# A spectrum stage cut anew: gates on GpSimd, groups of images normalised in place, a padded inverse transform

## The chip, the cores and the metric

One Trainium2 chip, all 8 cores, one program on each; the cores don't exchange data. The time is that of the slowest core, in microseconds (us) on the device, the median over the runs of a kernel. A core has five engines that work through queues of their own, in order: TensorE (PE, matrix products into PSUM), VectorE (DVE), ScalarE (ACT), GpSimd (POOL) and SyncE (SP, which here issues most of the DMAs). They wait for each other by semaphores.

## The reference, cut to what matters

Two "metaformer" layers on an input `x` of 2 x 32 images of 128x128, fp32. The change lies in the first half of the first layer, `x + conv(layernorm(x))`, and in small tables of its second half:

```python
xa_n = _inorm(xa, norm_g[0], norm_b[0])               # xa: every image, rows normalised
k = _fno_layer(xa_n, wK, wKs, bKs, (H // 2, W // 2))  # 16x16 low modes of a 2-d FFT, 32 heads
q = _fno_layer(xa_n, wQ, wQs, bQs, (H // 2, W // 2))  # and a skip, down-sampled by FFT
v = _fno_layer(xa_n, wV, wVs, bVs, (H, W))
scores = einsum('bhtd,bhsd->bhts', qs, ks) / ...      # over the T = 32 images of a batch
out = einsum('bhts,bhsd->bhtd', softmax(scores), vs)
projd = _fno_layer(out, wP, wPs, bPs, (H, W))         # 32x32 modes back to one channel
attention = _inorm(projd + xa, norm_g[1], norm_b[1])
...                                                   # two more spectral layers ("mixer")
# second half: a spectral state-space filter with 4 experts, weighted by gates
y_soft = softmax((log_weights + gumbel) / TEMPERATURE)
y_hard = one_hot(argmax(y_soft), 4)
weights = y_hard - y_soft + y_soft
out = einsum('btkd,k,kde->bte', U_plus, sigma ** 0.25, M_phi_plus) + ...
```

The kernel works in the spectral domain: the scores are made from the low modes, from a Gram matrix of the down-sampled images and from weights folded beforehand; the mixing over images is done on 64 kept modes `z`, and only then is it transformed back and added to `x`.

## The kernel before, in words

Each core holds the 32 images of one batch as `x` ("acts" in the profile, 128 rows by 32 images by 128 columns, 2 MB) and a second buffer `xa` of that size. It runs stages one after the other; each ends with a barrier over the engines. Within a stage each engine has one Python function that writes its queue in order; nothing reorders it. So the order of the code is the order of the work. Loops go over 8 slots (`NS`) of 4 images (`STEP`): the function `slot(t, u)` of each engine is called for t = 0 to 7, and the engines meet at semaphores within the slots.

`stage_spectrum` (0 to 106 us). SP loads `x` in four quarters, and tables. DVE takes row statistics (L188), with the gates and the two roots of sigma (`mats.gates`) between the second quarter and the third. It normalises rows into `xa` (L420); POOL does so for the last 8 images (L394), and then the weighted sums of the four experts' matrices M (L1929), whose last four loads it issues itself (L1896). `norm_in` (L440) scales one group of four images into one of 4 slots of a ring that lies in `x`; a slot is free when PE has read it and SP's store to `xn_d` has landed. PE transforms rows (L514), ACT copies to `yt` (L491) and weighs one matrix M by a gate (L1913), PE transforms columns (L522 to L525), DVE copies the modes out (L449, L451, L452), ACT the down-sampled part (L495). Between those copies DVE prepares weights (L569, `prepare`), special values and taps. ACT also copies 16 products of the STU filters out of PSUM (L2031). At the end come six small moves of the modes, one store of all spectra (L381), and the Gram product (L532, L468).

`stage_attention` (to 136). Scores, their softmax (shift L826, exponential L849), and the rounding of the spectra for fast products: `round_tables` splits into a high part on ACT (L711, L712) and a low part on POOL (L718). SP then loads the normalised images for the skip (`load_images`).

`stage_mix` (to 218). 16 steps. PE forms spectra of a group of heads (`fill`, L1003), DVE and POOL multiply them (L965, L966, L970, L951), PE sums them over images with the softmax weights (L1012). In steps 0 to 7 PE also mixes the images themselves (the skip), ACT copies them out (L978), SP stores them. The modes `z` are stored to memory after each half and loaded back with other partitions (L937, L679).

`stage_project` (to 266). Per slot ACT spreads `z` (L1298, L1299), PE transforms columns with a 64-row table `icols` (L1340), ACT copies (L1304), PE transforms rows (L1345), DVE adds to `xa` and takes statistics (L1260, L1264). POOL adds the skip (L1285), loaded group by group, and ACT weighs the second half of the M (L1913), whose last four loads come from SP. After slot 5 the first half of the images is normalised in a chain over PE (`moments`), DVE (`fold`, `invert`), POOL and ACT (`find_root`). SP loads `x` again after the last spread (L1240). `stage_mixer` follows, with the same transforms over 128-row tables (L1738, L1755).

## Time and profile before

| | |
|---|---|
| median of 3 runs | 793.12 us (791.58 to 801.06) |
| profiled execution | 791.38 us, span of its slowest core 789.6 us |
| cores | 773.2 to 789.6 us, mean granted clock 0.824 to 0.838 |
| busy, core 3 | PE 72%, DVE 62%, ACT 47%, POOL 25% of the span |
| stages, core 3 | spectrum 106.3, attention 30.5, mix 81, project 48, mixer and the rest 524 us |

The rows further down are of core 3, the slowest. A row of a timeline has the start in us, the length, the engine, the line, the operation with output and inputs, the shapes, and, in brackets, how long the engine had been idle before and what it waited for. A row with xN stands for N instructions in a run. The view of stretches gives busy time of each engine with its number of instructions, then the share of full speed at which TensorE's clock was granted (1.00 is 2.4 GHz, 0.50 is 1.2 GHz), the share of the DMA engines' time, and GB/s.

### The profile page before, as it was taken

The numbers are of one execution on the slowest core, as the hardware profiler recorded it, in microseconds if no ns is written. First come the engines' busy times: TensorE is split into PE (matmuls) and PEld (weight loads), VectorE is DVE, ScalarE is ACT, GpSimd is POOL, SyncE is SP. The second block draws the span as 40 slices with busy tenths as digits, with TensorE's granted clock in tenths as the row PEclk, the third lists the DMA queues.
The fourth block names the chain that finished last, engine by engine and source line by source line (L and its number), as shares of the span: only waits on it lengthen the run. The fifth ranks groups of instructions, "written<-read, shape, count | busy, mean of one in ns | idle before, by whom it ended". The sixth has DMA issues, their size and how long they took to land. (4 is left out here: it accounts for less than half of the span.)

```text
span 789.6 us, 9368 instructions; the slowest of 8 cores (773.2 to 789.6 us)
## 1 busy us (share of the span) xinstructions
PE 570.5 (72%) x2943; PEld 418.8 (53%) x2943; DVE 492.1 (62%) x1293; ACT 372.1 (47%) x812; POOL 198.3 (25%) x360
## 2 busy tenths in 40 slices
PE   0755753797489576874155499999999986799974
PEld 0433521221154454752033389999899975677762
DVE  4876656796425366778661488787788833522168
ACT  1632114342164357771454478887787832221034
POOL 0553055485362434346620000000000000000007
PEclk9987767798855688897555599999999995899958
DMA  7775148127275000000277453534335332100000
GB/s 210 200 250 144 35 89 187 36 61 193 44 184 154 9 1 0 2 1 1 75 185 188 123 168 92 162 94 150 103 91 158 96 68 55 40 1 1 0 1 27
DMA packets 78099, 72.60 MB, mean 92 GB/s; under 512 B 12017, under 2 KB 73329, under 8 KB 76258
## 3 DMA queue, kind: packets, MB, share of 16 engines
q1 hardware_dynamic: 73122, 65.71, 31.3%
q10 hardware_dynamic: 4352, 4.20, 2.0%
q0 software_dynamic: 576, 2.10, 0.9%
q8 instruction: 24, 0.39, 0.2%
q14 instruction: 25, 0.20, 0.1%
HBM read 56.14 MB, written 14.40 MB: 89 GB/s over the span
## 5 line engine op out<-in xcount | busy, mean ns | idle before, releaser
L2286 DVE TENSOR_TENSOR s_w_low<-s_psw,s_w_high 128x288 fp32r<-128x288 f32 (+1 forms) x256 | 106.5, 448 | 19.2 <-ACT s_w_high L2250 18.9
L2250 ACT ACTIVATE s_w_high<-s_psw 128x288 fp32r<-128x288 f32 (+1 forms) x256 | 100.9, 407 | 28.0 <-PE s_psw L154 26.9
L152 PE MATMUL s_psw<-s_t_high,s_x_high 128*128 128x288 f32 (+1 forms) x256 | 76.1, 297 | 18.0 <-DVE s_x_low L2277 17.8
L2270 DVE TENSOR_TENSOR s_t_low<-s_t_low,s_t_high 128x306 fp32r<-128x306 f32 (+1 forms) x128 | 59.2, 463 | 35.4 <-ACT s_t_high L2234 35.3
L153 PE MATMUL s_psw<-s_t_high,s_x_low 128*128 128x288 f32 (+1 forms) x256 | 75.6, 295 | 0.0
L154 PE MATMUL s_psw<-s_t_low,s_x_high 128*128 128x288 f32 (+1 forms) x256 | 75.4, 295 | 0.0
L2234 ACT ACTIVATE s_t_high<-s_t_low 128x306 fp32r<-128x306 f32 (+1 forms) x128 | 57.6, 450 | 26.0 <-DMA s_t_low<-g_d 16.1
L2399 POOL MEMSET stu_me_low<- 128x24 f32 x4 | 0.3, 123 | 265.3 <-POOLq L2127 265.3
L152 PEld LDWEIGHTS s_psw<-s_t_high,s_x_high 128*128 128x128 f32 x256 | 49.1, 192 | 24.9 <-DVE s_t_low L2270 19.7
L153 PEld LDWEIGHTS s_psw<-s_t_high,s_x_low 128*128 128x128 f32 x256 | 49.0, 192 | 5.3
L154 PEld LDWEIGHTS s_psw<-s_t_low,s_x_high 128*128 128x128 f32 x256 | 49.1, 192 | 0.0
L514 PE MATMUL s_psa<-s_rows,acts 128*128 128x256 f32 x64 | 20.9, 486 | 24.6 <-DVE acts L440 24.6
L1467 DVE BATCH_NORM_STATS2 st<-s_f 128x6 f32<-128x128 f32 x96 | 20.4, 277 | 19.3 <-ACT s_f L1633 19.3
L1738 PEld LDWEIGHTS s_psa<-s_rows,s_xg 128*128 128x128 f32 x128 | 19.7, 230 | 23.3 <-ACT s_xg L1657 15.3
L1738 PE MATMUL s_psa<-s_rows,s_xg 128*128 128x128 f32 x128 | 21.3, 321 | 14.5 <-ACT s_xg L1657 9.9
L514 PEld LDWEIGHTS s_psa<-s_rows,acts 128*128 128x128 f32 x64 | 14.8, 242 | 29.9 <-DVE acts L440 24.2
L152 PE MATMUL s_acc<-s_w_high,stu_me_high 128*128 128x512 f32 x72 | 28.5, 396 | 1.6 <-DVE s_w_low L2286 1.6
L154 PE MATMUL s_acc<-s_w_low,stu_me_high 128*128 128x512 f32 x72 | 28.4, 395 | 0.0
L153 PE MATMUL s_acc<-s_w_high,stu_me_low 128*128 128x512 f32 x72 | 28.4, 395 | 0.0
L2682 POOL TENSOR_TENSOR s_part_b<-s_kept,s_g 128x512 f32<-128x512 f32 x2 | 3.0, 1511 | 99.1 <-DVE s_g L2610 99.1
L1012 PE MATMUL s_psz<-s_y,prob_t 128*32 128x512 f32 x160 | 26.7, 665 | 1.4 <-DVE s_y L966 1.1
L1003 PE MATMUL s_psd<-s_d,s_pick 64*128 64x512 f32 x64 | 17.2, 556 | 13.4 <-DMA acts<-xn_d 4.8
(448 smaller groups left out, 1550.7 us busy)
## 6 DMA issues: line engine op xcount, KB each, us to landing
s_t_low<-g_d SPq DMA_DIRECT2D x96, 153.0 KB
s_t_low<-g_d SPq DMA_DIRECT2D x32, 136.0 KB
xt_d<-xa ACTq DMA_DIRECT2D x16, 256.0 KB, 4.4
s_mload<-in_M_phi_plus SPq DMA_DIRECT2D x6, 512.0 KB, 6.6
s_mload<-in_M_phi_minus SPq DMA_DIRECT2D x6, 512.0 KB, 7.4
s_x_low<-xt_d SPq DMA_DIRECT2D x3, 1024.0 KB, 8.2
g_d<-big SPq DMA_DIRECT2D x2, 1120.0 KB, 16.2
acts<-in_x SPq DMA_DIRECT2D x4, 512.0 KB, 8.2
```

Source lines behind the costliest of these rows:

```text
L152: matmul(out, lhs[0], rhs[0], start=start, stop=False)
L153: matmul(out, lhs[1], rhs[0], start=False, stop=False)
L154: return matmul(out, lhs[0], rhs[1], start=False, stop=stop)
L514: mm = pe.matmul(ps_a[:, u, j, :], xn[:, t % SLOTS, j, :], rows[:, :], start=True, stop=True)
L1003: mm = pe.matmul(out[:, h, :], mixing.pick[at:at + 64, oc, :], d[at:at + 64, nh, c, :], start=True, stop=True)
L1012: mm = pe.matmul(psz[at:at + T, nh, :], w[:, oc, :], product(n, j)[:, 512 * h:512 * h + 512], start=(oc == 0 and j < 2), stop=(oc == OCS - ...
L1467: ins = v.bn_stats(st[:, one, :], x[:, one, :])
L1738: mm = pe.matmul(ps_a[:, t % 2, j, :], xg[:, t % 2, j, :], rows[:, :], start=True, stop=True)
L2234: act.activation(tf[0][:, m % RING, 0:width], raw[:, m % RING, 0:width], ACT.Copy).then_inc(t_high, 1)
L2250: act.activation(spread(w[0], n, q, s), bank(n, q, s), ACT.Copy).then_inc(w_high, 1)
L2270: v.tensor_tensor(tf[1][:, m % RING, 0:width], raw[:, m % RING, 0:width], tf[0][:, m % RING, 0:width].bitcast(F32), ALU.subtract).then_inc ...
L2286: v.tensor_tensor(spread(w[1], n, q, s), bank(n, q, s), spread(w[0], n, q, s).bitcast(F32), ALU.subtract)\
```

## The change: what it does

- **Spectrum.** The gates go from DVE to POOL, as some 36 tiny operations (sums and maxima as chains of additions); DVE only inverts their sum, and ACT takes their exponential behind both square roots of the norms. The roots of sigma stay on DVE, now behind the first quarter's statistics. Groups of four images are row-normalised and scaled one by one, in place in `x`, three ahead of PE; the ring and its waits are gone. The filter products get a PSUM bank of their own: four are made at the start, two in each slot. The down-sampled modes share a bank with the others (partitions 64 to 127), and one DVE copy takes both. Weighing, filter copies, stores of spectra and of filters are spread over the slots; three of the six moves go to ACT's queue. Weight preparation moves one slot back.
- **Attention.** The exponential comes before both roundings; a dummy exponential stands ahead of it. The image load is cut into two halves with a semaphore each.
- **Mix.** The skip products move from steps 0 to 7 to steps 2 to 7, 10 and 11; the last two use PSUM bank 0. M is split on POOL in quarters at steps 2, 4, 6, 8. The first half of `z` is stored and loaded back during the second; the second half is divided between SP's and ACT's queues.
- **Project.** `icols` and `z` get 128 rows; the added 64 are zero. `x` is loaded (2 MB) before the fifth skip load instead of at the end. `moments` of the first half comes at the end of PE's slot 5, `fold`, `invert` and the two roots each earlier.

```diff
 @block.sync   # spectrum
+            mats.load_sigma(sp)
             for q in range(4):
                 sp.dma_start(x[:, OWN * q:OWN * q + OWN, :], ...).then_inc(x_loaded[q], 16)
...
+            for s in range(NS + NORMS):
+                if s < NS:
+                    sp.wait_ge(xn_ready, s + 1)
+                    sp.dma_start(a["xn_d"][images(s)].rearrange("i h w -> h i w"), x[:, images(s), :]).then_inc(xn_stored[s // 4], 16)
...
+                if s >= NORMS:
+                    t = s - NORMS
+                    sp.wait_ge(spec_copied, t + 1)
+                    sp.dma_start(sub(a["xf_d"], ...), xfs[:, images(t), :]).then_inc(stored, 16)
+                    if t in (3, 5):
+                        filters.store(sp, t // 4)
+            move_low(sp, [(att.xl, 0, 0), (att.xl, 0, 1), (att.xw, 1, 0)])
 @block.gpsimd
+            mats.gates(p)
             p.wait_ge(rowvar_ready, 1)
 def norm_in(s):
-                u = s % SLOTS
-                if s >= SLOTS:
-                    v.wait_ge(rows_done, s - SLOTS + 1)
-                    v.wait_ge(xn_stored[u], 16 * (s // SLOTS))
...
-                    ins = v.tensor_scalar(xn[:, u, j, :], xa[:, one, :], scale[:, one], k.norm_b[:, 0:1], ALU.mult, ALU.add)
+                    ins = v.tensor_scalar(x[:, one, :], xa[:, one, :], scale[:, one], k.norm_b[:, 0:1], ALU.mult, ALU.add)
 # attention, ACT
+            s.activation(mx[:, :], att.eyes[:, 0:G], ACT.Exp).then_inc(exp_tried, 1)
+            s.wait_ge(shifted, 1)
+            s.activation(sx[:, :, :], sc[:, :, :], ACT.Exp).then_inc(exped, 1)
             s.wait_ge(att.mixing.part_loaded, 16)
             att.mixing.round_tables(s, 0)
-            s.wait_ge(shifted, 1)
-            s.activation(sx[:, :, :], sc[:, :, :], ACT.Exp).then_inc(exped, 1)
 # mix, PE
-            pe.wait_ge(mixing.xin_loaded, 16 * PARTS)
...
-                if n < 4 * ROUNDS:
+                if n in SKIPS:
+                    q = SKIPS.index(n)
...
 # project
-        z = sb("s5_z", [64, 2, STEP, 2, NM])
+        z = sb("s5_z", [128, 2, STEP, 2, NM])
+            v.memset(z[64:128, :, :, :, :], 0.0).then_inc(z_padded, 1)
```

How the order changes at three places. In the rows of the order, "waits" names the semaphores that an instruction waits for.

POOL's queue in the spectrum, before, from the row normalisation of its images (`acts` is `x`, `s_mload` a loaded M, `s_mp` and `s_mm` the two sums):

```order
L394 TENSOR_SCALAR xa<-acts,s_mean,s_rstd 128x128 [waits s1_rowvar_ready]
L394 TENSOR_SCALAR xa<-acts,s_mean,s_rstd 128x128 x7
L1896 DMA s_mload<-in_M_phi_plus 128x8x128 [waits s7_weighed]
L1896 DMA s_mload<-in_M_phi_minus 128x8x128 [waits s7_weighed]
L1929 TENSOR_TENSOR s_mp<-s_mp,s_mload 128x1024 [waits s7_weighed]
```

POOL's queue now, its first gate operations, and where the rows come (`s_z`, `s_one` are the gates' scratch):

```order
L1882 TENSOR_TENSOR s_z<-s_lw 128x4 [waits s7_gates_loaded]
L1884 TENSOR_SCALAR s_one<-s_z 128x1 [waits s7_chain]
L1884 TENSOR_SCALAR s_one<-s_one,s_z 128x1 [waits s7_chain] x2
L1896 TENSOR_SCALAR s_z<-s_z,s_one 128x4 [waits s7_chain]
L1884 TENSOR_SCALAR s_one<-s_t 128x1 [waits s7_exp_done]
L1884 TENSOR_SCALAR s_one<-s_one,s_t 128x1 [waits s7_chain] x2
...
L1914 MEMSET s_one 128x1 [waits s7_chain]
L399 TENSOR_SCALAR xa<-acts,s_mean,s_rstd 128x128 [waits s1_rowvar_ready]
L399 TENSOR_SCALAR xa<-acts,s_mean,s_rstd 128x128 x7
L1951 DMA s_mload<-in_M_phi_plus 128x8x128 [waits s7_weighed]
L1951 DMA s_mload<-in_M_phi_minus 128x8x128 [waits s7_weighed]
```

Every row before the row normalisation is new in this queue; the loads of M and the sums follow behind them.

DVE's queue in the spectrum before, from the first row normalisation (L420) and scaling (L440) on:

```order
L420 TENSOR_SCALAR xa<-acts,s_mean,s_rstd 128x128 [waits s1_chain]
L420 TENSOR_SCALAR xa<-acts,s_mean,s_rstd 128x128 x7
L440 TENSOR_SCALAR acts<-xa,s_scale,norm_b 128x128 [waits s1_rows_normed]
L440 TENSOR_SCALAR acts<-xa,s_scale,norm_b 128x128 x7
L420 TENSOR_SCALAR xa<-acts,s_mean,s_rstd 128x128 x16
L440 TENSOR_SCALAR acts<-xa,s_scale,norm_b 128x128 [waits s1_rows_normed]
L440 TENSOR_SCALAR acts<-xa,s_scale,norm_b 128x128 x3
L449 COPY s_xf<-s_psx 64x256 [waits s1_spec_done]
L451 COPY s_xl<-s_psx 64x4x16
L452 COPY s_xl<-s_psx 64x4x16
```

The same place now (L425 normalises rows, L433 scales; L1919 inverts the gates' sum):

```order
L443 TENSOR_SCALAR s_scale<-s_scale,norm_g 128x32 [waits s1_norm_loaded,s1_chain]
L433 TENSOR_SCALAR acts<-xa,s_scale,norm_b 128x128 [waits s1_chain]
L433 TENSOR_SCALAR acts<-xa,s_scale,norm_b 128x128 x3
L425 TENSOR_SCALAR xa<-acts,s_mean,s_rstd 128x128 x4
L433 TENSOR_SCALAR acts<-xa,s_scale,norm_b 128x128 [waits s1_chain]
L433 TENSOR_SCALAR acts<-xa,s_scale,norm_b 128x128 x3
L425 TENSOR_SCALAR xa<-acts,s_mean,s_rstd 128x128 x4
L433 TENSOR_SCALAR acts<-xa,s_scale,norm_b 128x128 [waits s1_chain]
L433 TENSOR_SCALAR acts<-xa,s_scale,norm_b 128x128 x3
L1919 RECIPROCAL s_one<-s_one 128x1 [waits s7_sum_ready]
L425 TENSOR_SCALAR xa<-acts,s_mean,s_rstd 128x128 x4
L433 TENSOR_SCALAR acts<-xa,s_scale,norm_b 128x128 [waits s1_chain]
```

The first scaling stood behind eight row normalisations and the first copies behind sixteen more; now groups of four alternate, with one wait for POOL behind the third group.

SP's queue in project, before, from the first skip loads (L1231) to the load of `x` (L1240) and the mixer's tables:

```order
L1231 DMA s_sk<-sk_d 128x4x128 x4
...
L1235 DMA s_pd<-in_dn_pos 12x512
L1231 DMA s_sk<-sk_d 128x4x128 [waits s5_sk_added] x2
L1896 DMA s_mload<-in_M_phi_plus 128x8x128 [waits s7_weighed]
L1231 DMA s_sk<-sk_d 128x4x128 [waits s5_sk_added]
L1896 DMA s_mload<-in_M_phi_minus 128x8x128 [waits s7_weighed]
L1231 DMA s_sk<-sk_d 128x4x128 [waits s5_sk_added]
L1896 DMA s_mload<-in_M_phi_plus 128x8x128 [waits s7_added2,s7_weighed]
L1896 DMA s_mload<-in_M_phi_minus 128x8x128 [waits s7_added3,s7_weighed]
L1240 DMA acts<-in_x 128x32x128 [waits s5_z_ready]
```

The same queue now:

```order
L1257 DMA s_sk<-sk_d 128x4x128 x4
...
L1261 DMA s_pd<-in_dn_pos 12x512
L1262 DMA acts<-in_x 128x32x128
L1257 DMA s_sk<-sk_d 128x4x128 [waits s5_sk_added] x2
L1951 DMA s_mload<-in_M_phi_plus 128x8x128 [waits s7_weighed]
L1257 DMA s_sk<-sk_d 128x4x128 [waits s5_sk_added]
L1951 DMA s_mload<-in_M_phi_minus 128x8x128 [waits s7_weighed]
L1257 DMA s_sk<-sk_d 128x4x128 [waits s5_sk_added]
L1951 DMA s_mload<-in_M_phi_plus 128x8x128 [waits s7_added2,s7_weighed]
L1951 DMA s_mload<-in_M_phi_minus 128x8x128 [waits s7_added3,s7_weighed]
```

The load of `x` has moved ahead of the last skip loads and of the four loads of M.

## Rows read from the trace of the kernel before

**Rows 1.** Stretches: length, busy per engine, granted clock, DMA share, GB/s.

```profile
0.00:18.00 18.00, 0.00 (x0) 0.00 (x0) 7.77 (x42) 2.92 (x4) 0.20 (x4) 1.00 0.73 203
18.00:28.00 10.00, 6.65 (x16) 3.85 (x16) 8.38 (x45) 3.86 (x11) 0.00 (x0) 1.00 1.00 253
219.00:232.00 13.00, 12.28 (x37) 8.54 (x38) 3.13 (x10) 8.73 (x17) 9.68 (x8) 0.50 0.81 205
232.00:245.00 13.00, 13.00 (x34) 6.78 (x33) 6.82 (x17) 6.63 (x13) 4.93 (x3) 0.50 0.20 54
245.00:256.00 11.00, 10.63 (x22) 4.38 (x20) 4.82 (x15) 5.64 (x8) 2.31 (x7) 0.51 0.92 259
266.00:300.00 34.00, 27.86 (x144) 23.68 (x144) 18.14 (x49) 21.20 (x43) 13.10 (x40) 0.80 0.01 2
```

**Rows 2.** Timeline of DVE, head: start, length, line, operation, [idle before].

```profile
12.32 0.15 DVE L1847 TENSOR_TENSOR s_z<-s_lw 128x4 f32<-128x4 f32 x1
...
21.03 2.98 DVE L188 BATCH_NORM_STATS2 s_st<-acts 128x6 f32<-128x128 f32 x15
...
31.55 2.35 DVE L420 TENSOR_SCALAR xa<-acts,s_mean,s_rstd 128x128 f32<-128x128 f32 x8
```

**Rows 3.** The same timeline, the slots and the tail of the spectrum.

```profile
36.09 10.17 DVE L420 TENSOR_SCALAR xa<-acts,s_mean,s_rstd 128x128 f32<-128x128 f32 x16
...
64.56 1.11 DVE L440 TENSOR_SCALAR acts<-xa,s_scale,norm_b 128x128 f32<-128x128 f32 x4 [7.99 <-DMA xn_d<-acts]
...
74.31 2.46 DVE L569 TENSOR_TENSOR s_t<-s_w 128x256 f32<-128x256 f32 x1
...
95.70 0.24 DVE L452 COPY s_xl<-s_psx 64x64 f32<-64x64 f32 x1
101.28 0.19 DVE L468 COPY gram<-s_psa 128x32 f32<-128x32 f32 x1 [5.33 <-PE s_psa L532]
```

**Rows 4.** DVE's groups of instructions, 46 to 96 us: busy, mean ns, idle before.

```profile
L569 DVE TENSOR_TENSOR s_t<-s_w 128x256 f32<-128x256 f32 x4 | 5.3, 1329 | 0.1
L569 DVE TENSOR_TENSOR s_w<-s_w,s_herm 128x256 f32<-128x256 f32 x8 | 3.6, 448 | 0.2
```

**Rows 5.** The timeline of POOL: spectrum, and norm chain of project.

```profile
28.30 6.60 POOL L394 TENSOR_SCALAR xa<-acts,s_mean,s_rstd 128x128 f32<-128x128 f32 x8 [27.85 <-DVE s_var L416]
...
73.91 2.58 POOL L1929 TENSOR_TENSOR s_mm<-s_mm,s_mload 128x1024 f32<-128x1024 f32 x1 [12.66 <-ACT s_mload L1913]
...
250.10 1.08 POOL L1093 TENSOR_SCALAR s_n_e<-s_n_m 128x16 f32<-128x16 f32 x1 [9.78 <-DVE s_n_m L1086]
...
256.51 0.21 POOL L1114 TENSOR_SCALAR s_n_y<-s_n_y 128x16 f32<-128x16 f32 x1
```

**Rows 6.** Issues of DMAs: KB each, median us from issue to landing.

```profile
s_mload<-in_M_phi_minus POOLq DMA_DIRECT2D x2, 512.0 KB, 18.3
```

**Rows 7.** The timeline of ACT in attention.

```profile
130.25 1.28 ACT L849 ACT_TABLE_LOAD   x1
```

**Rows 8.** The timeline of DVE in mix, and the first row of project.

```profile
151.65 1.23 DVE L970 TENSOR_TENSOR s_y<-s_psd,big 128x1024 f32<-128x1024 f32 x1 [2.57 <-PE s_psz L1012]
...
186.17 1.23 DVE L970 TENSOR_TENSOR s_y<-s_psd,big 128x1024 f32<-128x1024 f32 x1 [4.33 <-ACT big L984]
...
194.22 1.23 DVE L970 TENSOR_TENSOR s_y<-s_psd,big 128x1024 f32<-128x1024 f32 x1 [1.16 <-PE s_psz L1012]
...
204.41 1.22 DVE L970 TENSOR_TENSOR big<-s_psd,big 128x1024 f32<-128x1024 f32 x1
218.11 0.25 DVE L1250 TENSOR_SCALAR big<-big,dc 1x32 f32<-1x32 f32 x1 [12.48 <-DMA acts<-z_d]
```

**Rows 9.** The timeline of PE in project, then in the mixer stage.

```profile
225.44 2.07 PE L1340 MATMUL s_psb<-s_icols,s_z 64*128 64x128 f32 x8
...
267.07 3.76 PE L1738 MATMUL s_psa<-s_rows,s_xg 128*128 128x128 f32 x16
...
278.54 1.05 PE L1755 MATMUL s_psb<-s_icols,s_z 128*128 128x128 f32 x8
```

More of the change, by code:

```diff
@@ L462, in _ @@
-            norm_rows(range(2 * STEP), 1)
-            norm_in(0)
-            norm_in(1)
-            norm_rows(range(2 * STEP, NI - OWN), 2)
+            norm_in(0)
+            for s in range(1, NORMS):
+                norm_rows(s)
+                norm_in(s)
+            mats.invert_sum(v)
+            def slot(s, u):
+                if during(s + NORMS, NORMS):
+                    if STEP * (s + NORMS) < NI - OWN:
+                        norm_rows(s + NORMS)
+                    norm_in(s + NORMS)
+                v.wait_ge(spec_done, s + 1)
+                src = ps_x[:, u, 0:STEP * NM].rearrange("p (i m) -> p i m", m=NM)
+                v.tensor_copy(both[:, images(s), :], src)
+                dst = xls[:, :, images(s)].rearrange("p m i -> p i m")
+                v.tensor_copy(dst[:, :, 0:16], src[0:64, :, 0:16])
+                v.tensor_copy(dst[:, :, 16:32], src[0:64, :, 48:64]).then_inc(spec_copied, 1)
+                if 1 <= s <= 4:
+                    att.weights.prepare(v, 2 * s - 2)
+                    att.weights.prepare(v, 2 * s - 1)
+                if s == 5:
+                    att.weights.special(v)
+                    att.weights.products(v)
+                if s == 6:
+                    mats.taps(v)
@@ L1321, in _ @@
             run_slots(s, slot, NS)
-            first.find_root2(s, 0)
         @block.tensor
@@ new lines, in gates, with fold @@
+    def gates(self, p):
+        link = Chain(p, self.chain)
+        tt = lambda o, x, y, op: link(p.tensor_tensor(o, x, y, op))
+        ts = lambda o, x, s1, s2, op0, op1=None: link(p.tensor_scalar(o, x, s1, s2, op0, op1) if op1 is not None
+                                                      else p.tensor_scalar(o, x, s1, s2, op0))
+        lw, oh, ys, z4, t4, u4, one, masks = self.lw, self.oh, self.ys, self.z4, self.t4, self.u4, self.one, self.masks
+        mask = self.stu.mask
+        def fold(op, x):
+            ts(one[:, 0:1], x[:, 0:1], x[:, 1:2], None, op)
+            for i in range(2, 4):
+                ts(one[:, 0:1], one[:, 0:1], x[:, i:i + 1], None, op)
+        p.wait_ge(self.gates_loaded, 48)
+        tt(z4[:, :], lw[:, 0, :], lw[:, 1, :], ALU.add)
+        fold(ALU.max, z4)
+        p.tensor_scalar(z4[:, :], z4[:, :], one[:, 0:1], None, ALU.subtract).then_inc(self.exp_in, 1)
+        p.wait_ge(self.exp_done, 1)
+        fold(ALU.add, t4)
+        p.tensor_scalar(one[:, 1:2], one[:, 0:1], 1.0, None, ALU.mult).then_inc(self.sum_ready, 1)
+        p.wait_ge(self.sum_inverted, 1)
@@ L2014, in transform @@
     def transform(self, pe, first, last):
-        pe.wait_ge(self.loaded, 32)
+        if first == 0:
+            pe.wait_ge(self.loaded, 32)
         for n in range(first, last):
@@ L2022, in transform @@
                       start=True, stop=True).then_inc(self.done, 1)
-        pe.wait_ge(self.copied, last)
     def keep(self, s, first, last):
@@ L2031, in keep, with store @@
             s.activation(dst, self.ps[:, n % 2, 0:width].rearrange("p (d k) -> p d k", k=KC[c]), ACT.Copy).then_inc(self.copied, 1)
-    def store(self, sp):
-        for pair in range(2):
-            sp.wait_ge(self.copied, 2 * NC * (pair + 1))
-            sp.dma_start(sub(self.a["g_d"], pair * 128 * GW, [[GW, 128], [1, GW]]), self.g[:, pair, :]).then_inc(self.stored, 16)
+    def store(self, sp, pair):
+        sp.wait_ge(self.copied, 2 * NC * (pair + 1))
+        sp.dma_start(sub(self.a["g_d"], pair * 128 * GW, [[GW, 128], [1, GW]]), self.g[:, pair, :]).then_inc(self.stored, 16)
     def finish(self, sp):
```

377 lines of the change are left out of this document (192 added, 185 removed).

## The prediction

> **What bounds the kernel now.** I read the stages as stretches of the span first, then in each stage the engine whose wait ends last. Only the first 266 us change. In the last two thirds every instruction keeps its place, so they are costed at nothing.
>
> *Spectrum, 0 to 106.3.* VectorE (DVE) is the spine. Its statistics of the images are cut in two by the gates and the sigma roots, from 12.32 until 21.03 [rows 2]. The first normalised group leaves at about 35 (eight row normalisations from 31.55, then its four scalings). Two things then stretch its slots. While GpSimd (POOL) runs long tensor operations, DVE's are slowed: 16 row normalisations took 10.17 us from 36.09, where 8 undisturbed ones took 2.35, and four weight products averaged 1.33 us where eight others took 0.45 [rows 2 to 5]. And at 64.56 DVE had stood 7.99 us for a store to free a slot of its ring [rows 3]. Copies of the last group end at 95.9. The Gram product is copied out at 101.28, and the stage ends at 106.3, because the one store of the spectra (512 KB) is issued last.
>
> *Mix, 136.8 to 218.1.* DVE is the spine again, three products of 1.22 us a step. It loses 2.57 us ahead of 151.65 to a PE that stood for the image load, 4.33 us ahead of 186.17 behind ScalarE (ACT), which waited for a skip store, and 1.16 us ahead of 194.22. After its last product at 204.41 it waits 12.48 us for the round trip of z through memory [rows 8].
>
> *Project, 218.1 to 265.9.* PE is busy for 12.28, 13.00 and 10.63 us of three stretches of 13, 13 and 11, at a granted clock of 0.50, its 1.2 GHz level [rows 1]. Eight 64-row products take 2.07 us there. In the next stage the same count with 128 rows takes 1.05 us, at 0.80 over 266 to 300, although PE idles more there and starts after an idle 10 us [rows 1, 9]. ACT's work in the three stretches sums to 21.0 us. Then comes the norm chain of the first half on POOL, which begins at 250.10 after 9.78 us of waiting, and ends the stage [rows 5].
>
> **The change, part by part.**
>
> *Spectrum, head.* 8.7 us (gates and sigma) leave the gap between the statistics, and the sigma roots fall into the wait for the second load. The end of the statistics then hangs on 2.1 MB of images: 10.3 us at the 203 GB/s of the first stretch [rows 1], some 3 us to start, and 1.65 us for the last quarter make 15; small loads share the queue, so I take 16.5, where it was 24.0. From there to the scales the chain is the same 7.5 us (24.0 to 31.55). Four row normalisations (half of the 2.35) and four scalings (1.11) follow [rows 2, 3]: group 0 at about 26.3 instead of 35.1.
>
> *Spectrum, slots.* What DVE still issues: row normalisations of five more groups 5 x 1.15 = 5.8, scalings of seven 7 x 1.12 = 7.8, copies 8 x 0.65 = 5.2 (three copies overlap), weight preparation 28 products x 0.46 and two small ones 13.3, special values and products 3.2, taps 2.4: 37.7. Uncovered PE latency, three to four waits of 1.3 to 1.5 as now, 5. The ring's wait of 7.99 goes, since groups are now scaled in place. That is 26.3 + 37.7 + 5 = 69. To this comes what POOL's long operations take from DVE: nothing at best, all their time (six joins and two scalings, 18 us) at worst. Before, it cost about 10 (5.5 in the row normalisations, 4.5 in the products), so I take 9: last copy near 78, before 95.9.
>
> The Trainium skill ("SBUF — State Buffer", § Who interferes with whom) says that a DVE instruction with two SBUF inputs contends with a GpSimd instruction that reads SBUF, each blocking the other for its whole length. The rows agree: a product that starts at 74.31 under a POOL operation of 2.58 us takes 2.46. By that rule alone the whole 18 us would be paid and the last copy would come at 87.
>
> *Spectrum, tail.* Gram 5.1, its copy and the barrier: 6.5 us, because the spectra are now stored group by group and ACT's queue takes half the six moves. End at about 85: **-21**. Cover: about 17 MB must cross in this stage, 69 us at the 253 GB/s of the busiest stretch [rows 1], so DMA alone allows no end below some 75. Bounds: -12 (all 18 us paid) to -27 (no blocking, and then the DMA floor is next).
>
> *The gates on POOL.* Some 36 chained tiny operations. The nearest row is a chained operation of 0.21 us in the norm chain, 0.3 from start to start; the worst took 1.08 [rows 5]. The exponential now comes after both roots (near 25); some 24 operations behind it end at 33 to 40 by the first price, at 51 by the second. Behind them in POOL's queue stand the eight row normalisations (6.6 to 7), two load issues, and the joins; the first weighing on ACT waits for the gates with a copy for PE queued behind it. DVE itself now waits once for POOL, at the reciprocal of the gates' sum after group 2, with every later group behind it: it gets there near 31, the sum is ready near 28 (four operations after the exponential) or 31 by the dearer price, so nothing is lost. I take 39 for the gates and 46 for the rows. The POOL-issued loads land up to 18.3 us after issue [rows 6]: joins end near 80, just under cover of DVE's 85. If that cover goes, it costs one for one.
>
> *Attention.* The exponential is moved ahead of the rounding and its table stays loaded: the 1.28 us load leaves ACT's queue [rows 7], and the second rounding still feeds POOL's last split. **-1.2**, bounds 0 and -1.7 (the split then waits for its data).
>
> *Mix.* Skip products begin at step 2, so nothing waits for the images: the product of 151.65 comes at about 148 (two more of 1.22 and the waits between them, from the point at which PE now stands for the images), 3.6. The 4.33 stall goes, since skips 6 and 7 come after z's copy and the first store is long done, and the 1.16 behind it: 5.5. Eight steps still carry a skip. **-9.1**, bounds -6 (a late image load holds step 2) and -10.5. The z trip: first half stored and loaded under the last steps, second half over two queues; 12.5 becomes about 9.8. **-2.7**, bounds -1.5 and -4.
>
> *Project.* The padding gives each L1340 product 128 rows. If the clock then rises to 2.4 GHz, PE's 35.9 us become 18 and ACT's 21.0, 2.6 a slot, bind: the slots take about 24.5 where they took 36.9. The chain of norms starts one slot earlier, but meets POOL's joins, and its last weighing waits for M loads behind the now early 2.1 MB of x (8 us at 253 GB/s). I take 36.3 for the stage, before 47.8: **-11.5**. If the clock stays, only the earlier chain gains: -2. At best -14.
>
> The Trainium skill ("TensorE: Matmul & The Clock Gate", § What's actually happening) says that the engine's recent busyness releases the clock. Here a PE that is busy nearly without a break stays at 0.50, so the trace does not bear that out as the whole rule. By it, padding would change nothing and the sum would be 9.5 us smaller.
>
> **Sum.** -21 - 1.2 - 9.1 - 2.7 - 11.5 = -45.5. The profiled execution took 791.38 us (span 789.6), 1.7 below the median of the runs; so 746 against it, 747 against the median.
>
> **Rivals.**
> 1. *The clock stays at 1.2 GHz.* For: half of project's products already had 128 rows and the clock was 0.50 all the same, and zeros add no real work. Against: 128-row products after an equal idle time start at the same pace in the next stage (16 in 3.76 us from 267.07) and have doubled it by 278.54 [rows 9]. The page on the clock gate named above gives this case. Project gives -2 instead of -11.5: about **756**.
> 2. *POOL takes over the spectrum.* Gates near 51, or the full 18 us of blocking: the stage ends at 91 to 95, about **753 to 757**. For: DVE has little slack over the join chain. Against: the chained row of 0.21 us.
> 3. *The early load of x pushes out what project waits for* (skip loads 4 to 7, the last M loads), and the shorter slots wait: project gains nothing, about **758**.
> 4. *Slower.* GpSimd starved: its small operations cost 1.08 each beside DVE's normalisations, the gates end beyond 55, the rows beyond 62, and the four loads run in series with their joins, 18.3 + 2.4 each: POOL ends near 145 to 150, the spectrum 40 us later than now. With the other terms (-24.5) that is about **810**. It turns slower once POOL's chain ends beyond 131. Against: four such loads were in flight together before.
> 5. *It does not do what it says*: a wait at another place holds the same chain (the stores ahead of the value load at SP, the second filter store) so that the spectrum's gain is a third, and one of the others fails too: about **770 to 790**.
>
> **Chances.** Forecast 0.60, rival 1 0.14, rival 2 0.14, rival 3 0.04, rival 5 0.05, rival 4 0.03. The likeliest case gives **747 us**. The range 732 to 768 takes in the bounds of the spectrum and mix and rivals 1 to 3. This kernel's measurement tells about 2% from no change: faster than 777 has 0.92, within 2% 0.05, slower 0.03.
>
> **What the changed profile would show.** Spectrum: last copies at 76 to 82, no wait of DVE for a store, POOL's last join before them; if DVE waits for PE behind a held ACT copy, the gates were late. Mix: no idle over 1 us ahead of an L970. Project: granted clock above 0.8 from its second slot on, eight products in 1.05, ACT without idle; a clock of 0.50 refutes the step on the padding. Wrong would be above all: a spectrum longer than 95, or project over 44 us.

## The result, and the profile of the changed kernel

The changed kernel takes **755.75 us** (median of 4 runs, 752.4 to 759.13), the kernel before 792.35 beside it (4 runs): a ratio of 0.954, with a 95% interval of 0.948 to 0.961, which is 36.6 us saved. Forecast were 747 us and a range of 732 to 768. The direction and the range held; the time lies 8.75 us above the forecast.

In the profiled execution of the changed kernel (757.99 us, span 756.2) the cores of one die ran longer than those of the other, so lengths of stages are means over the 8 cores; rows are of core 2, the slowest.

| stage (us) | before | after | difference | forecast difference |
|---|---|---|---|---|
| end of the statistics, in spectrum | 24.7 | 16.4 | -8.3 | |
| group 0 (the first four images) leaves | 36.2 | 25.2 | -11.0 | |
| last copies | 94.8 | 83.4 | -11.4 | |
| spectrum, to the first product of attention | 106.2 | 90.9 | -15.3 | -21 |
| attention | 31.4 | 30.7 | -0.7 | -1.2 |
| mix, to its last product | 66.6 | 56.4 | -10.2 | -9.1 |
| trip of z | 12.3 | 11.8 | -0.5 | -2.7 |
| project | 48.2 | 39.9 | -8.3 | -11.5 |
| start of the mixer stage | 264.7 | 229.8 | -34.9 | -45.5 |

(Differences of rounded means: the lines sum to -35.0.) The 10.6 us that are missing at the mixer's start lie in three places: spectrum 5.7, z 2.2, project 3.2. Mix gave 1.1 more than forecast, attention 0.5 less.

**Spectrum.** First VectorE's (DVE's) timeline, whose rows answer to [rows 2, 3]: start, length, line, operation, and in brackets the idle time before and its releaser.

```profile
24.58 1.12 DVE L433 TENSOR_SCALAR acts<-xa,s_scale,norm_b 128x128 f32<-128x128 f32 x4
...
29.97 0.15 DVE L1919 RECIPROCAL s_one<-s_one 128x1 f32<-128x1 f32 x1
...
33.81 0.42 DVE L457 COPY s_both<-s_psx 128x256 f32<-128x256 f32 x1 [1.47 <-PE s_psx L525]
...
38.82 2.05 DVE L570 TENSOR_TENSOR s_w<-s_w,s_herm 128x256 f32<-128x256 f32 x4
...
45.21 4.76 DVE L570 TENSOR_TENSOR s_w<-s_w,s_herm 128x256 f32<-128x256 f32 x4
...
50.93 3.48 DVE L433 TENSOR_SCALAR acts<-xa,s_scale,norm_b 128x128 f32<-128x128 f32 x4
...
70.05 0.18 DVE L615 TENSOR_TENSOR s_ci<-s_w,s_skip 1x32 f32<-1x32 f32 x1
70.27 2.23 DVE L615 TENSOR_TENSOR s_ci<-s_ci,s_skip 1x32 f32<-1x32 f32 x1
...
83.13 0.25 DVE L460 COPY s_xl<-s_psx 64x64 f32<-64x64 f32 x1
88.38 0.19 DVE L472 COPY gram<-s_psa 128x32 f32<-128x32 f32 x1 [5.01 <-PE s_psa L533]
```

The reciprocal at 29.97 waited for nothing: GpSimd's (POOL's) gates were in time. The wait of 7.99 us for a store [rows 3] is gone, and PE's latency shows in three waits only (1.47, 1.55, 0.36). What is left is slow work: four scalings of L433 take 1.12 at 24.58 and 3.48 at 50.93; four products of L570 take 2.05 at 38.82 and 4.76 at 45.21; and a product of 1x32, 0.18 us at 70.05, takes 2.23 right behind it. POOL's timeline tells what ran beside them (L399 normalises rows, L1984 joins a weighed matrix M to its sum, L1998 scales a sum):

```profile
37.96 0.10 POOL L1914 MEMSET s_one<- 128x1 f32 x1
38.04 7.25 POOL L399 TENSOR_SCALAR xa<-acts,s_mean,s_rstd 128x128 f32<-128x128 f32 x8
...
47.32 2.36 POOL L1984 TENSOR_TENSOR s_mp<-s_mp,s_mload 128x1024 f32<-128x1024 f32 x1
...
70.06 2.40 POOL L1984 TENSOR_TENSOR s_mp<-s_mp,s_mload 128x1024 f32<-128x1024 f32 x1 [8.03 <-ACT s_mload L1968]
...
76.88 1.90 POOL L1998 TENSOR_TENSOR s_mm<-s_mm,s_sq 128x1024 f32<-128x1024 f32 x1
```

The gates end at 38.06 and POOL's last scaling at 78.8, ahead of DVE's end. The join that starts at 70.06 lasts 2.40 us, and the 1x32 product that starts at 70.27 lasts until the join is over. The row normalisations, with one tensor as input, do not act so: beside them (38.04 to 45.29) the four products at 38.82 keep their pace, and over all cores the 40 products of L570 that ran there took 0.40 to 0.56 us each.

**Mix.** The longest idle time ahead of a product of L989 (L970 before, [rows 8]) is now 0.67 us:

```profile
132.27 1.22 DVE L989 TENSOR_TENSOR s_y<-s_psd,big 128x1024 f32<-128x1024 f32 x1 [0.67 <-PE s_psz L1034]
...
178.11 1.22 DVE L989 TENSOR_TENSOR big<-s_psd,big 128x1024 f32<-128x1024 f32 x1
...
191.05 0.25 DVE L1276 TENSOR_SCALAR big<-big,dc 1x32 f32<-1x32 f32 x1 [4.02 <-DMA big<-z_d]
```

From the end of the last product to the first work on z it is 11.7 us, where it was 12.48. SP's rows show the trip, first of the kernel before (core 3), then of the changed one, where ACT's queue issues two more stores (181.81) and two more loads (184.61) at the same time:

```profile
188.50 1.82 SPq L937 DMA_DIRECT2D z_d<-acts  x4
...
208.10 1.82 SPq L937 DMA_DIRECT2D z_d<-acts  x4
211.36 0.31 SPq L679 DMA_DIRECT2D big<-z_d  x1
```

```profile
181.81 0.81 SPq L937 DMA_DIRECT2D z_d<-acts  x2
184.40 0.78 SPq L678 DMA_DIRECT2D big<-z_d  x2
```

Before, too, the first half of z was stored early (188.50) and had landed again by 198.07, ahead of the last product's end at 205.63. So in both kernels the trip carries the second half alone, and its parts are nearly alike. From the last product to the stores it is 2.5 us in both, from there to the loads 3.3 and now 2.6, and from there to the last landing 6.7 and now 6.6. The four loads of 128 KB each land one behind the other, 1.0 to 1.2 us apart, whether one queue issues them (before: 214.71, 215.91, 217.12, 218.08) or two (187.77, 188.95, 190.06, 191.02).

**Project.** Stretches, with the columns of [rows 1]:

```profile
191.00:195.00 4.00, 2.12 (x10) 2.15 (x11) 0.65 (x3) 1.88 (x5) 3.02 (x3) 0.50 0.91 211
195.00:204.00 9.00, 8.08 (x40) 5.53 (x39) 4.70 (x15) 8.82 (x16) 1.92 (x2) 0.93 0.94 237
204.00:208.00 4.00, 4.00 (x24) 2.43 (x24) 3.52 (x7) 2.41 (x4) 1.87 (x2) 1.00 1.14 283
208.00:213.00 5.00, 2.04 (x9) 0.80 (x8) 3.42 (x11) 4.02 (x7) 4.95 (x3) 1.00 0.71 185
213.00:216.00 3.00, 3.00 (x11) 2.18 (x10) 0.29 (x2) 0.10 (x1) 2.92 (x3) 0.57 0.39 114
```

The granted clock is 0.50 in the first 4 us and 0.93 in the next 9, where ScalarE (ACT) is busy for 8.82 of 9 and binds, as forecast. In the 5 us from 208 PE is busy for 2.04 only, and in the 3 us behind them the clock is 0.57. The timelines of ACT and POOL show what they waited for, and SP's what the loads stood behind:

```profile
208.78 1.15 ACT L1968 ACTIVATE s_mload<-s_mload,s_t 128x1024 f32<-128x1024 f32 x1 [2.35 <-DMA s_mload<-in_M_phi_plus]
...
217.38 1.15 ACT L1968 ACTIVATE s_mload<-s_mload,s_t 128x1024 f32<-128x1024 f32 x1 [4.28 <-DMA s_mload<-in_M_phi_plus]
```

```profile
206.13 4.79 POOL L1311 TENSOR_TENSOR xa<-s_sk,xa 128x512 f32<-128x512 f32 x3 [9.21 <-DMA s_sk<-sk_d]
```

```profile
192.35 0.81 SPq L1262 DMA_DIRECT2D acts<-in_x  x1
193.27 9.04 SPq L1257 DMA_DIRECT2D s_sk<-sk_d  x2
202.35 0.85 SPq L1951 DMA_DIRECT2D s_mload<-in_M_phi_plus  x1
```

The load of `x` leaves at 192.35 and lands at 205.14. The two skip loads behind it need 9.04 us to be issued, 8.13 of them for the first, which lands at 206.06. POOL's skip additions wait for these two, and ACT's weighings for the loads of M that follow them. ACT in turn holds PE, and PE's pace falls: eight products took 1.05 us from 197.24, and take 2.08 from 213.82, in the stretch where the clock is 0.57, after PE had been busy for 2.04 of 5 us.

### The profile page after: what moved, and what is told of

Same layout as the page of the kernel before. It is cut to its first block and busy times, and to the rows that moved or that the text cites. A ratio compares the mean times of both kernels' runs of the same rounds, so it can differ in the third digit from the quotient of the medians.

```text
span 756.2 us, 9390 instructions; the slowest of 8 cores (737.8 to 756.2 us)
## 1 busy us (share of the span) xinstructions
PE 544.7 (72%) x2943; PEld 408.6 (54%) x2943; DVE 493.3 (65%) x1272; ACT 367.1 (49%) x804; POOL 207.3 (27%) x395
## 5 line engine op out<-in xcount | busy, mean ns | idle before, releaser
L2317 ACT ACTIVATE s_w_high<-s_psw 128x288 fp32r<-128x288 f32 (+1 forms) x256 | 100.5, 405 | 27.2 <-PE s_psw L155 25.9
L153 PEld LDWEIGHTS s_psw<-s_t_high,s_x_high 128*128 128x128 f32 x256 | 49.3, 193 | 22.6 <-DVE s_t_low L2337 17.4
L153 PE MATMUL s_acc<-s_w_high,stu_mo_high 128*128 128x512 f32 x68 | 26.8, 394 | 0.0
L154 PE MATMUL s_acc<-s_w_high,stu_mo_low 128*128 128x512 f32 x68 | 26.8, 394 | 0.0
L155 PE MATMUL s_acc<-s_w_low,stu_mo_high 128*128 128x512 f32 x68 | 26.8, 393 | 0.0
```

The lines of the kernel that those rows point to most:

```text
L153: matmul(out, lhs[0], rhs[0], start=start, stop=False)
L154: matmul(out, lhs[1], rhs[0], start=False, stop=False)
L155: return matmul(out, lhs[0], rhs[1], start=False, stop=stop)
L2317: act.activation(spread(w[0], n, q, s), bank(n, q, s), ACT.Copy).then_inc(w_high, 1)
```

## The experiments

Each kernel from e1 to e10 is the changed one with one edit, except e6, which is the kernel before with one edit; v2 to v4 build on each other. Times stand against the kernel before on the same chip (medians of 789.82, 790.65 and 791.02 us).

**e1: POOL's joins cut to two columns.**

```
  join_step: on acc[:, cut], load[:, n, cut], cut = slice(0, 2) where h == 0
  scale_sum: on acc[:, 0:2] where h == 0
```

> The changed kernel, but POOL's six joins of the M and its two scalings in the spectrum work on 2 of 1024 columns (the sums of M are then not those of the reference; all waits and loads stay). Theory A, POOL's long operations hold something that DVE's two-input operations need: the weight products return to 0.42 to 0.45 us each, the tiny ones to 0.18, the stretched scalings to 1.12; 15 to 17 us leave DVE, the last copies come at 66 to 69 instead of 83.4 (mean of the cores), if the DMAs (17 MB, 69 us at 253 GB/s) allow it, and the kernel takes 12 to 16 us less. Rival B, the slow operations come from DMA traffic of 250 to 270 GB/s or from ACT beside them: they stay slow, last copies at 81 to 84, time within 2 us.

The sums of M are then made in two of 1024 columns only; all loads and waits stay. 738.44 us (one run). Last copies at 67.9 instead of 83.4, the spectrum ends at 77.0 instead of 90.9, all other stages of the table stay within 0.7. The same rows of DVE, core 0 of this run:

```profile
45.36 1.82 DVE L570 TENSOR_TENSOR s_w<-s_w,s_herm 128x256 f32<-128x256 f32 x4
...
48.13 1.29 DVE L433 TENSOR_SCALAR acts<-xa,s_scale,norm_b 128x128 f32<-128x128 f32 x4
...
61.06 0.18 DVE L615 TENSOR_TENSOR s_ci<-s_ci,s_skip 1x32 f32<-1x32 f32 x1
```

4.76 became 1.82, 3.48 became 1.29, 2.23 became 0.18. So POOL's joins and scalings take 15.5 us from DVE, of the 18.0 that they last (six of about 2.36 and two of 1.9). The tail, from the last copies to the stage's end, grows from 7.5 to 9.1 us, so 13.9 of the 15.5 reach the stage's end.

**e2: the padding undone. e6: the padding alone, in the kernel before.**

```
e2: - icols [128, 128], "idft_cols_padded"; z 128 rows, its rows 64 to 127 zeroed
    + icols [64, 128], "idft_cols"; z 64 rows
e6: the reverse, in the kernel before
```

> The changed kernel with the 64-row table and z in project, as before; all else stays. Theory A, the rows of the products decide the granted clock: it is 0.50 through project's slots, eight products take 2.07, PE bounds again, project goes from 40.0 us to 45 to 47, the kernel to 761 to 763. Rival B, busyness decides, and the clock rose for another reason (the shorter wait ahead, the mix before it at 1.00): the clock stays near 0.8, project at 40, the kernel within 1.5 us of 755.8.

> The kernel before with one part of the change: table and z of project padded with zeros to 128 rows. Theory A, the padding alone lifts the clock from the second slot on: PE's products halve, project goes from 48.2 us to 40 to 42 (ACT's 2.6 us a slot and the chain after slot 5, which is not moved, bind), the kernel takes 6 to 8 us less than before (ratio 0.990 to 0.993). Rival B, zeros do not lift the clock: 0.50, project 48, ratio 1.000.

e2: 762.31 us, ratio 0.966 (0.962 to 0.970); project 46.6 instead of 39.9. e6: 782.05 us, ratio 0.988 (0.983 to 0.994); project 38.9 instead of 48.2. Stretches of e2, core 3:

```profile
191.00:204.00 13.00, 10.97 (x34) 7.52 (x35) 3.26 (x11) 9.50 (x16) 4.92 (x4) 0.50 0.92 225
204.00:217.00 13.00, 13.00 (x33) 6.59 (x33) 6.58 (x16) 7.34 (x12) 8.85 (x6) 0.50 0.79 208
217.00:229.00 12.00, 11.94 (x26) 5.59 (x26) 5.86 (x18) 6.31 (x11) 6.44 (x17) 0.50 0.34 85
```

and one of e6, core 7:

```profile
219.00:232.00 13.00, 13.00 (x64) 8.82 (x63) 7.67 (x22) 11.60 (x21) 9.91 (x8) 0.85 0.64 171
```

PE is busy for all of 13.00 us in a stretch of either kernel. With 64 rows the clock is 0.50 and 33 products run, with 128 rows, half of them zeros, it is 0.85 and 64 run. Padding alone is worth 9.3 us in the kernel before, and 6.7 in the changed one, where the loads hold the stage first.

**e3: the load of `x` moved from project into the mixer stage.**

```
-  project, SP:     sp.dma_start(k.x, a["x"] ...).then_inc(first.x_loaded, 16)
+  stage_mixer, SP: the same line, behind the load of dft_raw
```

> The changed kernel with the 2 MB load of x taken out of project and issued as the second DMA of the next stage, whose first reader of x comes 37 us into it. Theory A, the early load delays skip loads 4 to 7, these POOL's queue, this the joins, these the last M loads, these ACT's last weighings and the norm chain: POOL's wait of 9.21 us falls below 4, ACT's waits for M (2.35 and 4.28) below 1.5 each, project goes from 40.0 to 35 to 37, the kernel to 751 to 753. Rival B, the last M loads wait for the joins on DVE and POOL and the DMA queues are not what holds them: project stays at 39 to 40, the kernel within 1.5 us; Rival C, the mixer now waits for x: its first use of x comes late and the kernel is 1 to 5 us slower.

751.56 us, ratio 0.951 (0.946 to 0.957); the interval overlaps that of the changed kernel, so the time alone would not decide. The stage does: project 34.8 instead of 39.9, and it stays at 34.7 to 35.7 in the three later kernels with this edit, against 39.2 to 39.9 in the changed kernel, e1, e4, e5, e7 and e10, which have it in project. POOL, core 6:

```profile
191.31 7.58 POOL L1310 TENSOR_TENSOR xa<-s_sk,xa 128x512 f32<-128x512 f32 x6 [12.05 <-DMA s_sk<-sk_d]
202.24 1.27 POOL L1310 TENSOR_TENSOR xa<-s_sk,xa 128x512 f32<-128x512 f32 x1 [3.35 <-DMA s_sk<-sk_d]
```

Six skip additions run at once, and the wait of 9.21 is 3.35. The norm chain starts at 210.55 instead of 216.97. `x` is now issued at 225.3, lands in 11.1 us, and is first read at 262.22: its early place gained nothing and cost 5.1 us.

**e4: the gates back on DVE**, between the statistics as before, all else as changed.

```
-  POOL: mats.gates(p)      + DVE, after q == 1: mats.gates(v)
   (the reciprocal inside gates; ACT's exponential right after gate_roots)
```

> The changed kernel with the gates back on DVE, behind the statistics of the second quarter, and their exponential on ACT ahead of the roots; all else stays. Theory A, DVE is the spine and POOL's gates lie beside it: group 0 comes at 29 to 30.5 instead of 25.2, the last copies at 87 to 88 instead of 83.4, the spectrum ends 4 to 5 us later, the kernel takes 759 to 761. Rival B, POOL's chain of joins sets the pace, and it starts 8 to 10 us earlier here, so that its long operations meet less of DVE's work: last copies within 1.5 us of 83.4, kernel 754 to 757.

759.45 us, ratio 0.958 (0.953 to 0.963). The statistics end at 25.9 instead of 16.4; 2.52 us of that DVE waits for the gates' tables, which are loaded behind the images here. Of the 9.5 us only 4.8 are left at the last copies; 3.9 of the other 4.7 are PE's latency: from group 0 to the last copies DVE waits 0.79 us for PE (mean of the cores), instead of 4.73. So moving the gates is worth some 5 us of the spectrum, or 3.7 of the time, and not the 8.7 that leave DVE's head.

**e5: skip products in steps 0 to 7 again.**

```
-  SKIPS = (2, 3, 4, 5, 6, 7, 10, 11)
+  SKIPS = tuple(range(8))        (one PSUM bank, the store waits for 8 copies)
```

> The changed kernel with the skip products of mix at steps 0 to 7 again (all in PSUM bank 1, the image halves awaited where they are used); SP's order and the quartered split of M stay. Theory A, both parts of mix's gain lie in the place of the skips: PE stands for the images (3 to 4 us) and ACT's copy of the first half of z waits for a skip store (4 to 5): mix goes from 56.4 to 64 to 66. Theory B, only the image wait is in the skips, and the other half is SP's new order, in which the first skip store no longer stands behind the loads of M: mix 59 to 61.

753.9 us (one run); mix 58.1 instead of 56.4, the other stages unchanged. The place of the skips is worth 1.7 us.

**e10: SP's old order, and PE waits for both halves of the images at the head.**

```
   SP: wait m_split and four fetches of M, then store_skip(0), store_mixed(0)
   PE: for r in range(2): pe.wait_ge(mixing.xin_loaded[r], ...) ahead of step 0
```

> The changed kernel with two of mix's waits as before: PE stands ahead of step 0 until both halves of the images are loaded, and SP issues the four loads of M (which wait for the split) ahead of the first skip store. The skips stay at the new steps. Theory A, the gain of mix (10.2 us) came from these two waits and not from the place of the skips (1.7): mix goes from 56.4 to 63 to 66, with an idle of 2 to 4 us on DVE in the first steps and one of 4 us or more after the eighth. Theory B, with the skips behind step 1 neither wait can hurt, because the queue has slack: 56 to 59.

771.87 us (one run): mix 70.5 instead of 56.4, more than either theory said. DVE, then ACT, core 1:

```profile
133.00 1.23 DVE L989 TENSOR_TENSOR big<-s_psd,big 128x1024 f32<-128x1024 f32 x1 [2.71 <-ACT big L1003]
...
177.65 1.23 DVE L989 TENSOR_TENSOR s_y<-s_psd,big 128x1024 f32<-128x1024 f32 x1 [10.74 <-ACT big L1003]
```

```profile
176.10 0.60 ACT L1009 ACTIVATE acts<-s_psz 128x512 f32<-128x512 f32 x1 [13.88 <-DMA sk_d<-acts]
```

Two waits, 2.71 and 10.74, make 13.45 of the 14.1 us. The first is of the kind of 151.65 [rows 8], the second of that of 186.17: ACT's copy cannot overwrite `acts` before the first skip store has read it, and that store stood behind M's loads on SP. So the gain of mix is in SP's order and in the wait for the images, far more than in the place of the skips.

**e9: the loads of the skips wait until z is loaded**, so that nothing of SP competes with z.

```
+  if i == 0 and n == 0: sp.wait_ge(att.mixing.z_loaded, 16 * Z_LOADS)
```

> The changed kernel, with the first skip loads of project held back until the last loads of z have landed. Theory A, the loads of z share the DMA engines with 1 MB of skip loads, which is why halving their queue gave only 0.5 us: the trip of z goes from 11.8 to 9.5 to 10.5 us, project loses at most 1 (the first skip is needed 6 us later), the kernel 0.5 to 2 us faster. Theory B, z's 2048 packets of 256 bytes are bound by themselves: the trip stays at 11.5 to 12 and project grows by 2 to 4, since POOL's adds start later.

763.03 us (one run). The trip of z takes 11.5 us instead of 11.8; project grows to 44.3, since the skip additions now wait for their late loads. So the loads beside it do not bound the trip: without them z's four loads still land 0.8 to 1.2 us apart (core 0: 187.66, 188.85, 189.97, 190.81).

**e7: the exponential behind the first rounding again.**

> The changed kernel with attention's exponential behind the first rounding again (its table is still loaded beforehand). Theory A, in the changed kernel the first rounding waits for the spectra's DMA until 1.2 to 2.7 us after the exponential could start, so the exponential ahead of it costs nothing, and behind it it comes 4 to 5 us later, with the softmax and the mixing weights behind it: mix starts 2 to 4 us later, attention 30.5 becomes 32.5 to 34.5. Theory B, the softmax has slack, because POOL's low parts end the stage in either order: attention stays at 30 to 31 and only the load of the table (1.28 us) was the gain.

756.33 us (one run); attention 33.3 instead of 30.7. In the changed kernel DVE's sum of the exponentials comes

```profile
112.21 0.42 DVE L830 TENSOR_REDUCE s_sm<-s_sx 128x8 f32<-128x256 f32 x1 [0.48 <-ACT s_sx L850]
```

and here (core 1)

```profile
115.91 0.42 DVE L830 TENSOR_REDUCE s_sm<-s_sx 128x8 f32<-128x256 f32 x1 [4.55 <-ACT s_sx L852]
```

With the order undone, the exponential waits behind a rounding whose data land late (ACT had idled 19.34 us for them). The order is worth 2.6 us now, in a stage that gained 0.7 in all: with it undone the stage is 1.9 us longer than before, although the 1.28 us of the table load are gone. 0.8 of that is the first rounding, which starts 22.6 us into the stage instead of 21.8. The rest is POOL again: its last splits (L718, 4.84 us from 115.64 on core 1) now run beside the softmax's last two products on DVE (L805), which take 1.68 and 2.08 us there instead of 0.42 and 0.38, 2.96 us more.

**Three versions.** v2 is e3 with the last two joins and the scalings of M moved from the spectrum into attention. v3 is v2 with the scaling of groups 3 to 7 on ACT instead of DVE. v4 is v2 with three products and a reduction of the constant term (`dct`, `att.dc`) moved behind the copies of `mix_t`.

```
v2  spectrum:  mats.join(p, 0, 0, 6)     attention: mats.join(p, 0, 6, 8)
v3  ACT slot:  s.activation(x, xa, Identity, scale=scale, bias=norm_b)
v4  DVE:       the lines of dct and att.dc below the copies of mix_t
```

> The changed kernel with x loaded in the mixer stage, and the last two joins and the two scalings of M on POOL (8.6 us) moved from the spectrum to attention, behind the value tables, where POOL stood idle for 8.65 us and DVE's products read PSUM. Theory A (POOL's long operations stop DVE's two-input ones, whatever their size): the small products of special values (2.23, 2.21, 1.74, 1.75 us) return to 0.18, last copies at 76 to 78 instead of 83.4, spectrum at 84 to 85.5, attention unchanged within 1 us, kernel 744 to 746. Rival B: attention's POOL queue now ends later, the low parts of the tables come 2 to 4 us later, and half of it is lost: kernel 748 to 750.

> The kernel v2 with the scaling of groups 3 to 7 moved from DVE to ACT, at the head of ACT's slots. Theory A, DVE is still the spine: 5 scalings of 1.12 us and what POOL stretches in them leave it, last copies 4 to 7 us earlier than in v2 (70 to 73), kernel 738 to 741. Rival B, the chain DVE rows, ACT scaling, PE, ACT copy is now longer in each slot and ACT's queue holds it up: last copies within 2 us of v2, kernel 743 to 746. Below 68 the DMAs (17 MB) would be next.

> The kernel v2 (x loaded in the mixer stage, the end of the joins in attention) with the three tiny products of the constant term moved behind the softmax on DVE, out of the stretch in which POOL joins. Theory A, the joins in attention stopped DVE's tiny two-input products (1.82 and 2.21 us, 0.18 without) ahead of the softmax: the shifted scores come 3 to 4 us earlier, attention goes from 34.5 to 31 to 32, the kernel from 748.3 to 744 to 746. Rival B, the two-input products that remain (the sum of scores, the shift) now meet the joins instead: attention stays above 33, kernel 747 to 749.

| | us | ratio, 95% | spectrum | attention | project |
|---|---|---|---|---|---|
| changed | 755.75 | 0.954 (0.948 to 0.961) | 90.9 | 30.7 | 39.9 |
| v2 | 748.33 | 0.945 (0.940 to 0.950) | 83.9 | 34.5 | 35.7 |
| v3 | 763.14 | 0.963 (0.959 to 0.967) | 94.9 | 34.5 | 35.0 |
| v4 | **746.0** | 0.943 (0.941 to 0.946) | 83.8 | 32.5 | 34.7 |

v2 takes 7.0 us from the spectrum. Part comes back in attention, and its rows show the mechanism again. POOL, then DVE, core 1:

```profile
99.85 1.90 POOL L1999 TENSOR_TENSOR s_mp<-s_mp,s_sq 128x1024 f32<-128x1024 f32 x1
101.70 1.90 POOL L1999 TENSOR_TENSOR s_mm<-s_mm,s_sq 128x1024 f32<-128x1024 f32 x1
```

```profile
99.80 1.21 DVE L813 TENSOR_TENSOR s_w<-s_xw,s_factors 128x1024 f32<-128x1024 f32 x1
...
101.52 0.27 DVE L806 TENSOR_TENSOR s_dct<-s_dcv 1x32 f32<-1x32 f32 x1
101.82 1.82 DVE L806 TENSOR_TENSOR s_dct<-s_dct,s_dcv 1x32 f32<-1x32 f32 x1
```

The 1x32 product at 101.82 lasts until POOL's scaling ends at 103.6. The large product at 99.80, whose factor lies in PSUM, takes its usual 1.21 under a POOL operation that starts at 99.85: it is not held. v4 takes the tiny products out from under POOL and gets 2.0 us of attention back (by the stage; the intervals of v2 and v4 overlap). On core 1 of v2 POOL's operations stretch three operations of DVE, two tiny ones and the shift of the scores, to 1.82, 2.21 and 1.75 us, 5.0 more than usual. In v4 they add 3.0 to three others, the shift and the softmax's last two products, which take 0.76, 1.31 and 2.10 us where 0.42, 0.42 and 0.38 are usual. v4's interval lies wholly below the changed kernel's: the best version. v3 loses, because a scaling on ACT puts DVE, ACT, PE and ACT again in one chain; DVE, core 4:

```profile
46.78 0.42 DVE L458 COPY s_both<-s_psx 128x256 f32<-128x256 f32 x1 [9.30 <-PE s_psx L538]
...
60.54 0.42 DVE L458 COPY s_both<-s_psx 128x256 f32<-128x256 f32 x1 [9.30 <-PE s_psx L538]
```

## Why the prediction was right or wrong

**Spectrum: -15.3, forecast -21. The term for POOL's blocking was mis-sized.** Of the forecast's parts, group 0 came at 25.2 (26.3), and from there to the last copies e1, without the joins, takes 67.9 - 25.2 = 42.7 us: just the 37.7 of work and 5 of latency in the sum. The blocking was put at 9 and is 15.5. That is 6.5 too little; the head gave back 1.1, and the tail took 7.5 instead of 7. The step that failed is the choice between the ends 0 and 18: I carried over the share that the kernel before had paid, about 10. It had paid 10.7, 5.5 in the row normalisations and 5.2 in three products; besides the one at 74.31 [rows 3], these two, of 0.42 us otherwise, met POOL's scalings of M:

```profile
76.81 2.00 DVE L569 TENSOR_TENSOR s_ci<-s_ci,s_t 128x256 f32<-128x256 f32 x1
78.85 2.00 DVE L569 TENSOR_TENSOR s_t<-s_w 128x256 f32<-128x256 f32 x1
```

But DVE also stood idle from 56.57 to 64.56 [rows 3], and POOL's timeline of that kernel has two joins just there:

```profile
56.43 2.35 POOL L1929 TENSOR_TENSOR s_mm<-s_mm,s_mload 128x1024 f32<-128x1024 f32 x1 [2.44 <-ACT s_mload L1913]
58.91 2.34 POOL L1929 TENSOR_TENSOR s_mp<-s_mp,s_mload 128x1024 f32<-128x1024 f32 x1
```

Those 4.7 us cost nothing only because DVE waited for the store. The change took that wait out, which the forecast counted as a gain of 7.99, without charging the joins that it had covered. With them the 10.7 become 15.4, close to the 15.5 of e1.

The Trainium skill ("SBUF — State Buffer", § Who interferes with whom) says that the later of two contending instructions is blocked for the other's whole length, whatever its own size. For POOL's joins and scalings the trace agrees (a 1x32 product of 0.18 us takes 2.23 beside a join of 2.40), and the last copies at 83.4 lie between the 87 by that rule and the forecast's 78, nearer to the rule. For POOL's row normalisations it does not: they read SBUF too, and the products beside them took 0.40 to 0.56 us. So the prediction's eight undisturbed row normalisations, 2.35 us from 31.55 [rows 2], were indeed undisturbed, although POOL normalised rows beside them from 28.30 to 34.90 [rows 5].

The gates went as forecast: they end at 38.06 (39), the reciprocal finds its sum, and POOL ends at 78.8 (80). Rival 2 gave 753 to 757 for gates near 51 or the full 18 us of blocking. Its first case did not come; its second nearly did.

**Attention: -0.7, forecast -1.2.** The table load left the path, within the bounds. The forecast did not see that the order of the exponential would be worth 2.6 by itself (e7), nor that the early exponential keeps the softmax's products clear of POOL's splits.

**Mix: -10.2, forecast -9.1.** The size is right, the reasons are not, so that was luck. 3.6 us were put down to the skips' place; e5 gives 1.7. The stall of 186.17 was to go because skips 6 and 7 come after z's copy, with the first store long done; e5 puts the eight skips back in steps 0 to 7, and no such wait returns (the longest ahead of a product of L989 is 0.68 us on cores 0, 3, 4 and 6). It went because the first skip store is now issued ahead of M's loads, which the forecast did not mention: that order, with the images no longer awaited, is worth 14.1 in the new schedule (e10).

**Trip of z: -0.5, forecast -2.7. This step failed.** The early first half was no change, since the kernel before had it too. The second queue shortened the part up to the loads by 0.7 us. The loads themselves, 6.6 us of the 11.7, land one behind the other from two queues as from one, and e9 shows that the skip loads are not the reason. What holds them apart stays open.

**Project: -8.3, forecast -11.5.** The step on the padding held: e6 shows 9.3 us from it alone, e2 loses 6.7 without it, and rival 1 (the clock stays) is out. The rule cited there, from the Trainium skill ("TensorE: Matmul & The Clock Gate", § What's actually happening), makes recent busyness release the clock; PE busy for 13.00 of 13 us at 0.50 in e2, and at 0.85 in e6, does not bear it out as the whole rule. What failed is the price of the early load of `x`: the forecast let the chain's last weighing wait for loads behind it and still took 36.3. Rival 3, which had 0.04, came in part: the shorter slots do wait for skip and M loads, and the stage loses 5.1 us (e3: 34.8, below the forecast).

Of the signs to look for, these came: no wait for a store, joins over before the last copies, no idle over 1 us ahead of the mix products, eight products in 1.05 us. A clock above 0.8 from the second slot came up to 213 us; then it is 0.57 for 3 us. Missed were the last copies (83.4 against 76 to 82) and ACT without idle (2.35 and 4.28 us). With the measured terms the sum is -34.9 instead of -45.5, which accounts for the 8.75 us by which the time was missed, and 1.9 more. The range held, but it took in rivals 1 to 3, and 755.75 is also close to what rivals 1 and 2 gave (756; 753 to 757): that it held does not speak for the steps that missed.

## What to carry to other kernels

When an edit removes idle time from the engine that binds, reprice what another engine takes from it: interference that fell into waits is paid in full once the waits are gone (9 forecast, 15.5 paid). Count such interference by the length of the other engine's two-input operations that overlap, not by the size of one's own; a cheap cure is to keep tiny two-input products out from under long GpSimd additions and products, and to look at what comes to stand there instead (v4, e7). A load moved earlier in a queue is not free because its reader is far off: look at what stands behind it (e3).
